# Writes of key parts, gathers on two queues and the order of score products in a first cross attention

### What does this kernel compute?

```python
def _L0_xattn_ref(...):            # x: (2, 128, 128), ctx: (2, 2048, 128)
    q = layernorm(x) @ Wq + bq     # 16 heads of 8
    k = ctx @ Wk + bk
    v = ctx @ Wv + bv
    w = softmax(q k^T / sqrt(8))   # per head, over 2048 keys
    return (w v) @ Wo + bo
...
x = x + _L0_xattn_ref(...)         # then five more parts
```

### Which lines change?

Before, a chunk's three parts are written to DRAM together, one chunk at a time for the first batch (12 transfers); now each part is written by itself, two chunks at a time, as soon as it is complete (6 transfers). The gathers of the odd heads are issued by ScalarE, on its own queue: the first one after the copy of the fifth chunk of values, the other four after the last copy and ahead of its first exponential. On TensorE both score products of a step stand ahead of the maxima product, and `turn_max` stands behind the weighings.

```diff
@@ -95,6 +95,13 @@
         Qpart = {n: work[:, P * (n - 1):P * n].bitcast(BF16) for n in (1, 2, 3)}
         q_dram = nc.dram_tensor("q_parts_dram", (SLOTS, P, B * P), BF16).ap()
         k_dram = nc.dram_tensor("k_parts_dram", (SLOTS, P, B * SK), BF16).ap()
+        by_head = "s (d pair hh) n -> hh (s d) pair n"
+        k_of_head = k_dram.rearrange(by_head, d=8, hh=2)
+
+        def stack_rows(hh):
+
+            return slice(ODD * hh, ODD * hh + STACK)
+
         Qf = sb("Qf", [P, 3, B * P])
         identb = sb("identb", [P, P], BF16)
         mx = sb("mx", [P, NG, 16])
@@ -365,54 +372,49 @@
                 sp.dma_start(ctxT[:, 1024 * i:1024 * (i + 1)], ins["ctxT"][:, 1024 * i:1024 * (i + 1)]
                              ).then_inc(in_ctxT[i], 16)
 
-            def write_keys(first, last):
-
-                for done in ("k1_done", "k2_done", "k3_done"):
-                    sp.wait_ge(s[done], last)
+            def write_keys(part, first, last):
+
+                sp.wait_ge(s[f"k{part}_done"], last)
                 cols = slice(512 * first, 512 * last)
-                for part, slots in SLOTS_K.items():
-                    to = k_dram[slots, :, cols].rearrange("s p k -> p s k")
-                    sp.dma_start(to, Kpart[part][:, None, cols].to_broadcast(list(to.shape))).then_inc(s["k_out"], 16)
-
-            by_head = "s (d pair hh) n -> hh (s d) pair n"
-
-            def rows(hh):
-
-                return slice(ODD * hh, ODD * hh + STACK)
-
-            def gather_keys(first, last, b, n):
+                to = k_dram[SLOTS_K[part], :, cols].rearrange("s p k -> p s k")
+                sp.dma_start(to, Kpart[part][:, None, cols].to_broadcast(list(to.shape))).then_inc(s["k_out"], 16)
+
+            def gather_even(first, last, b, n):
 
                 keys = slice(SK * b, SK * (b + 1))
                 sp.dma_start(Kst[MAXROW:MAXROW + 2, first:last, keys],
                              ins["ones"][:, None, 0:SK].to_broadcast([2, last - first, SK])).then_inc(kst_in[n], 16)
-                for hh in range(2):
-                    sp.dma_start(Kst[rows(hh), first:last, keys],
-                                 k_dram.rearrange(by_head, d=8, hh=2)[hh, :, first:last, keys]).then_inc(kst_in[n], 16)
+                sp.dma_start(Kst[stack_rows(0), first:last, keys], k_of_head[0, :, first:last, keys]
+                             ).then_inc(kst_in[n], 16)
 
             sp.wait_ge(s["q_parts"], 1)
             for part, slots in SLOTS_Q.items():
                 to = q_dram[slots].rearrange("s p n -> p s n")
                 sp.dma_start(to, Qpart[part][:, None, :].to_broadcast(list(to.shape))).then_inc(s["q_out"], 16)
-            write_keys(0, 1)
+            write_keys(1, 0, 2)
+            write_keys(2, 0, 2)
             sp.wait_ge(s["pool_set"], 2)
             sp.wait_ge(s["q_out"], 16 * 3)
             for hh in range(2):
-                sp.dma_start(Qst[rows(hh), :, hh, :, :].rearrange("r pair b q -> r pair (b q)"),
+                sp.dma_start(Qst[stack_rows(hh), :, hh, :, :].rearrange("r pair b q -> r pair (b q)"),
                              q_dram.rearrange(by_head, d=8, hh=2)[hh]).then_inc(kst_in[0], 16)
-            for c in range(1, 4):
-                write_keys(c, c + 1)
+            write_keys(1, 2, 4)
+            write_keys(3, 0, 2)
+            write_keys(2, 2, 4)
+            write_keys(3, 2, 4)
             sp.wait_ge(s["k_zero"], 1)
-            sp.wait_ge(s["k_out"], 16 * 12)
-            gather_keys(0, 2, 0, 0)
+            sp.wait_ge(s["k_out"], 16 * 6)
+            gather_even(0, 2, 0, 0)
             sp.wait_ge(s["pool_set"], 3)
-            gather_keys(2, 4, 0, 1)
-            write_keys(4, 8)
+            gather_even(2, 4, 0, 1)
+            for part in (1, 2, 3):
+                write_keys(part, 4, 8)
             sp.wait_ge(s["pool_set"], 4)
-            gather_keys(4, 8, 0, 2)
+            gather_even(4, 8, 0, 2)
             sp.wait_ge(s["pool_set"], 5)
-            sp.wait_ge(s["k_out"], 16 * 15)
-            gather_keys(0, 4, 1, 3)
-            gather_keys(4, 8, 1, 4)
+            sp.wait_ge(s["k_out"], 16 * 9)
+            gather_even(0, 4, 1, 3)
+            gather_even(4, 8, 1, 4)
             for tile, name in ((wa0, "w_a0"), (wf0, "w_f0"), (wx1, "w_x1"), (wa1s, "w_a1s"), (wf1, "w_f1")):
                 sp.dma_start(tile[:, :], ins[name]).then_inc(s["in_late"], 16)
 
@@ -719,14 +721,14 @@
                 score(n)
                 if n < 4:
                     keep_busy(4, 7)
+                score(n + 1)
                 if n + AHEAD < N:
                     max_scores((n + AHEAD) // 2)
-                score(n + 1)
-                if k == 12 and g + 1 < NG:
-                    turn_max(g + 1)
                 if n >= 2:
                     weigh(n - 2)
                     weigh(n - 1)
+                if k == 12 and g + 1 < NG:
+                    turn_max(g + 1)
                 if k == 4 and g >= 1:
                     turn_out(g - 1)
             for n in range(N - 2, N):
@@ -1084,6 +1086,13 @@
                 act.wait_ge(s["k_psum"], c + 1)
                 act.activation(Kpart[1][:, 512 * c:512 * (c + 1)], banks[:, c % 4, :], ACT.Identity,
                                bias=wx0[:, WX0["bk"]]).then_inc(s["k1_done"], 1)
+
+            def gather_odd(first, last, b, n):
+
+                keys = slice(SK * b, SK * (b + 1))
+                act.dma_start(Kst[stack_rows(1), first:last, keys], k_of_head[1, :, first:last, keys]
+                              ).then_inc(kst_in[n], 16)
+
             act.wait_ge(s["pool_set"], 1)
             V0t = V0[:, 0:B * KT * 144].rearrange("p (t h e) -> p t h e", t=B * KT, h=H)
             for c in range(8):
@@ -1091,6 +1100,18 @@
                 act.activation(V0t[:, 4 * c:4 * c + 4, :, 0:8],
                                banks[:, 4 + c % 2, :].rearrange("p (t h e) -> p t h e", t=4, h=H), ACT.Copy
                                ).then_inc(s["v_done"], 1)
+                if c == 4:
+                    act.wait_ge(s["k_zero"], 1)
+                    act.wait_ge(s["k_out"], 16 * 6)
+                    gather_odd(0, 2, 0, 0)
+            act.wait_ge(s["pool_set"], 3)
+            gather_odd(2, 4, 0, 1)
+            act.wait_ge(s["pool_set"], 4)
+            gather_odd(4, 8, 0, 2)
+            act.wait_ge(s["pool_set"], 5)
+            act.wait_ge(s["k_out"], 16 * 9)
+            gather_odd(0, 4, 1, 3)
+            gather_odd(4, 8, 1, 4)
 
             def copy_out(g):
                 act.wait_ge(s["pv"], KT * (g + 1))
```

### What does the profiler show before the change?

How to read it: one execution, slowest core, us unless ns; L and a number is a source line. 1 busy time by engine, 2 the same in 40 slices (tenths; PEclk the granted TensorE clock), 3 DMA queues, 4 the chain that set the end, 5 groups by cost and what they waited for, 6 DMA issues and landing times.

```text
span 548.8 us, 11474 instructions
## 1 busy us (share of the span) xinstructions
PE 379.2 (69%) x4782; PEld 238.2 (43%) x4782; DVE 411.6 (75%) x888; ACT 188.3 (34%) x351; POOL 169.7 (31%) x207
## 2 busy tenths in 40 slices
PE   5859989999943322885881792549887896772754
PEld 2613434444511211374771451526655655461642
DVE  5648878888237876236897549899999999999736
ACT  2603667777810010234875234121311212111001
POOL 4860003000010000001799717752573393042000
PEclk9979999999976855698995655555555555556667
DMA  6899990000080000000000000000000000000000
GB/s 229 265 254 208 152 195 15 1 3 1 2 342 41 1 1 1 1 1 0 3 3 1 1 1 0 3 0 2 2 1 4 1 2 1 1 3 0 0 0 11
DMA packets 9917, 24.07 MB, mean 44 GB/s; under 512 B 746, under 2 KB 5994, under 8 KB 9482
## 3 DMA queue, kind: packets, MB, share of 16 engines
q1 hardware_dynamic: 9866, 23.35, 16.6%
HBM read 16.53 MB, written 6.82 MB: 43 GB/s over the span
## 4 chain that ended last, share of the span: by engine, by line
DVE 41%; PE 38%; issue 6%; DMA 6%; ACT 5%; POOL 3%; SPq 1%; POOLq 0%; DVEq 0%; ACTq 0%
PE banks L674 5%; PE banks L688 5%; DMA arena<-k_parts_dram 5%; DVE Qf L1679 3%; DVE arena L295 3%; PE banks L650 3%; PE banks L907 2%; DVE u1T L1664 2%; DVE wqk L1682 2%; PE banks L819 2%; PE banks L1042 2%; PE banks L951 1%; PE banks L920 1%; DVE arena L1586 1%; PE banks L879 1%
## 5 line engine op out<-in xcount | busy, mean ns | idle before, releaser
L1338 DVE TENSOR_REDUCE mx<-banks 128x2 f32<-128x1024 f32 x64 | 77.6, 1223 | 26.1 <-PE banks L650 25.0
L1106 ACT ACTIVATE PT<-banks 128x512 f32<-128x512 f32 x128 | 75.2, 597 | 48.4 <-PE banks L674 45.6
L674 PE MATMUL banks<-Qst,arena 128*128 128x256 bf16 x256 | 49.1, 277 | 2.6 <-issue 2.4
L494 POOL TENSOR_TENSOR ctxT<-arena 128x256 f32<-128x256 f32 x16 | 11.6, 731 | 109.1 <-ACT arena L1163 108.3
L688 PE MATMUL banks<-PT,arena 128*32 128x128 f32 x1024 | 42.6, 279 | 0.1
L1586 DVE SCALAR_TENSOR_TENSOR arena<-banks,wa1s,arena 128x254 f32<-128x254 f32 (+2 forms) x72 | 30.7, 474 | 4.0 <-ACT arena L1192 3.1
L650 PE MATMUL banks<-arena,Qst 64*128 64x512 bf16 x128 | 25.4, 393 | 9.8 <-DMA arena<-k_parts_dram 9.8
L688 PEld LDWEIGHTS banks<-PT,arena 128*32 128x32 f32 x1024 | 25.3, 109 | 12.3 <-issue 11.8
L615 PE MATMUL banks<-cst,XN 128*128 128x128 f32 x12 | 3.9, 422 | 36.3 <-DVE XN L1309 36.3
L1042 PE MATMUL banks<-arena,cst 128*128 128x224 f32 (+1 forms) x64 | 16.4, 434 | 16.7 <-ACT arena L1269 13.7
L954 PEld LDWEIGHTS banks<-work,arena 32*64 32x64 f32 x384 | 21.0, 219 | 15.2 <-issue 15.0
(11 more groups left out here) (374 smaller groups left out, 912.6 us busy)
## 6 DMA issues: line engine op xcount, KB each, us to landing
arena<-k_parts_dram SPq DMA_DIRECT2D x6, 768.0 KB
ctxT<-ctxT_dram SPq DMA_DIRECT2D x4, 512.0 KB, 6.7
arena<-ctx_dram SPq DMA_DIRECT2D x1, 2048.0 KB, 7.8
arena<-w_a_dram SPq DMA_DIRECT2D x1, 2048.0 KB, 12.3
k_parts_dram<-arena SPq DMA_DIRECT2D x4, 384.0 KB, 4.1
arena<-k_parts_dram SPq DMA_DIRECT2D x4, 384.0 KB
k_parts_dram<-arena SPq DMA_DIRECT2D x1, 1536.0 KB, 13.0
k_parts_dram<-arena SPq DMA_DIRECT2D x4, 256.0 KB, 4.0
```

The lines of the kernel that those rows point to most:

```text
L674: m = pe.matmul(banks[:, 4 + n % 2, 256 * i:256 * (i + 1)], Kst[:, pair, SK * b + P * k:SK * b + P * (k + 1)], Qst[:, pair, :, b, :], star ...
L1106: act.activation(PT[:, n % 4, :], banks[:, 4 + n % 2, :], ACT.Exp).then_inc(s["probs"], 1)
L1338: dve.tensor_reduce(mx[:, m // 8, 2 * (m % 8):2 * (m % 8) + 2], banks[:, 2 * (m % 2):2 * (m % 2) + 2, :], AX_X, ALU.max).then_inc(s["max_r ...
```

### How fast was the old version?

| | before |
|---|---|
| median of 3 runs | 548.75 us (547.67 to 550.68) |
| profiled execution, its own time | 550.56 us |
| span of its profile | 548.8 us |
| mean granted TensorE clock | 0.72 of full |
| PE, DVE, ACT, POOL busy | 69%, 75%, 34%, 31% |
| chain of waits, by line | score L674 5%, weigh L688 5%, DMA gather of keys 5%, maxima L650 3% |
| L1338 DVE reduction of the maxima | x64, 1223 ns each |
| L1106 ACT exponentials | x128, 597 ns each |
| L650 PE maxima product | 9.8 us of idle time before it, ended by DMA of keys |

### What happened to the run time?

The edit saved 1.4% of the run time.

The changed kernel took 540.11 us (median of 4 runs, 539.54 to 542.21) beside 548.21 us for the kernel before; the ratio is 0.9855, with a 95% interval of 0.9809 to 0.9901. A second measurement, of 12 runs beside 17 of the kernel before, gave 542.83 us for 546.87 and a ratio of 0.9919 (0.9882 to 0.9956). The medians differ by 8.1 us in the first and by 4.0 us in the second, and neither interval reaches 1. 543.8 us was predicted.

The account below looks back on a forecast made before the run. The prediction took TensorE's own pace to bound the first cross attention from 33.6 us, after a wait for the first keys. 548.75 less 4 for the order and 1 for the keys gave 543.8 us, between 539.5 and 549.0.

Parts of the forecast that it names:

- two score products in a row save 0.1 us a step: First cross attention, TensorE: the second score product needs 0.22 us, not 0.32, so the period falls from 1.55 to about 1.45.
- VectorE's load would take 1 us of the 5 back: First cross attention: VectorE, busy 11.2 of 12.8 us a group, loses slack with shorter periods; 1 us off, 4 remain.
- the 5 us: First cross attention: gain of the new order over some 50 periods that still have a maxima product, before VectorE's deduction.
- the first gather would start 3 us earlier: Keys of the first cross attention: six early writes instead of twelve let the first gather start about 3 us earlier.
- the third gather, as it stalls TensorE, would eat most of it: Third gather of keys, landing at 58.7 us, stalls TensorE 1.4 us; most of the earlier start meets this transfer.
- The risk that ScalarE's first exponential would wait for the late writes: ScalarE issues second-batch gathers first, so its first exponential, before at 47.07 us, waits for late writes; 1 us of 3 counted.
- The feared 5 to 6 us: Odd gathers delay late writes 5 to 6 us, TensorE idles, returns at half clock: about 552 us; slower by over 0.5%: 0.08.
- 4 us for the order: First cross attention: TensorE's new order gains 5 us less 1 us for VectorE's load, so 4 us.
- 1 us for the transfers: Keys of the first cross attention: of about 3 us from an earlier first gather, 1 us is counted.

### Why was the prediction right, and where it missed?

The main cause of the gain is TensorE's order in the attention's steps. TensorE was the limit there (busy 12.77 of the 12.83 us of a group of eight steps), and two score products that followed each other needed 0.54 us together instead of 0.32 each. The step fell from 1.55 to 1.44 us. With transfers taken out of the way (only 64 of the 2048 keys of the second batch fetched in both kernels) the old order took 545.43 us and the new one 539.79, on two chips, 0.24% and 1.37% below the kernel before on each; from its first exponential to its last copy the attention took 102.52 us and 97.27 in the traces. The second part of the cause is the second queue of transfers: with the new order alone, all gathers on one queue, the kernel gained only 3.0 us (543.81), because a stop of TensorE grew that the second queue removes. The transfers alone, with the old order, gained nothing (547.28 for 547.41).

**That two score products in a row save 0.1 us a step: right.** It was read from the one place before where they stood together. The reason is the switch between products on all 128 rows and pairs on 64 rows each. When the maxima products were made to use all 128 rows, with order, waits and banks unchanged, the gap before and behind them went: a score product took 0.23 us to the next start instead of 0.32. The page TensorEngine Tiling (Array Packing) of the Trainium skill says, under Key Properties, that changing the tiling mode drains TensorE. The traces agree with such a cost, about 0.1 us for each change.

**That VectorE's load would take 1 us of the 5 back: wrong.** This term was mis-sized. VectorE was busy 11.2 of the 12.8 us of a group, and the group of eight steps still shrank to 12.07 us, with VectorE busy 11.1 of them: by 0.76 or 0.1 for each step, so VectorE held back next to nothing. The row of maxima is now turned behind the weighings, and what TensorE's weight loads waited for it fell from 3.4 to 2.3 us over the attention. From the first exponential to the last copy the order was worth 5.25 us with few keys and 4.8 us with the transfers on two queues (101.79 and 96.99 us), so the 5 us were right as they stood, and 4 was too little.

**That the first gather would start 3 us earlier: wrong.** It was issued 0.9 us earlier, and the first maxima product was only 0.4 us earlier (33.23 for 33.62; in second traces of both kernels 32.82 and 32.94). The DMA engines had a share of 1.04 from 15 to 25 us before the change; the wait for SyncE's issuing was not what ended last, and the same bytes in six writes landed at nearly the same time.

**That the third gather, as it stalls TensorE, would eat most of it: it did not.** With the odd gathers on a second queue the transfers ended at about 71 us instead of 82, and no trace after shows that stall. But a second trace of the kernel before lacked it too, and so did the order alone with all gathers on one queue: the stall of 1.35 us that the prediction reckoned with was a chance of the one execution that it was read from.

**What the prediction did not see: a stop of TensorE behind busy DMA engines.** Before, it stood still for 2.40 us at 73.4 us (1.86 in a second trace) with nothing to wait for in the profile, and behind it the granted clock fell in the second trace, to a mean of 0.72 from 76 to 80 us. With the new order alone it was 3.67 us, with the granted clock at a mean of 0.62 in the 4 us behind it, and the kernel gained only 0.55% (543.81 us). With the same order and idle DMA engines the stop was gone. With the second queue the engines were nearly free when TensorE came to this place (share 0.09 from 71 to 77 us, for 1.04), and the stop was 0.29 us or less. From the first exponential to the last copy, which holds the stop and the slower clock behind it, the old order took 106.5 us in both traces and 102.5 with few keys, 4.0 us less (1.3 of it the third gather's wait in the first trace); the new order took 103.2 and 97.3, 5.9 us less.

The traces point to a fetch of TensorE's instructions. The profile has a queue named "q8 instruction", whose packets are 16 KB each. From 84 to 140 us they came every 9.0 to 9.3 us on average in the six traces with the old order and every 8.4 us in the four with the new one, so they keep TensorE's pace. TensorE always stopped behind the first score matmul after the third turning of the maxima, and it went on 1.4 to 1.6 us after a packet of this queue had landed, however late that was:

| kernel | packet landed | next score matmul | between them | stop |
|---|---|---|---|---|
| before | 74.37 us | 75.84 us | 1.5 us | 2.40 us |
| before, second trace | 72.56 | 74.03 | 1.5 | 1.86 |
| new order alone | 74.43 | 75.84 | 1.4 | 3.67 |
| writes alone changed | 72.75 | 74.27 | 1.5 | 1.44 |
| maxima on full rows | 71.28 | 72.88 | 1.6 | 0.45 |
| changed | 70.47 | 71.98 | 1.5 | 0.29 |
| changed, second trace | 70.43 | 71.93 | 1.5 | under 0.3 |
| transfers alone changed | 70.35 | 72.86 | 2.5 | none |
| old order, few keys | 65.46 | 72.81 | 7.4 | none |
| new order, few keys | 63.98 | 70.79 | 6.8 | none |

With few keys this packet started at 63.1 and 64.5 us, with all keys between 69.1 and 73.0. So it came late where the DMA engines were busy with keys, and with two queues it came just in time. No run moved the instructions themselves to another place, so this rests on the times in ten traces. The page Runtime: NRT & Kernel Launch of the Trainium skill says, under Instruction fetch mechanics, that the sequencer fetches its next block through a DMA queue of its own and that this is mostly hidden. If the stop is such a fetch, up to 3.67 us of it were not hidden here.

**The risk that ScalarE's first exponential would wait for the late writes: right in kind, small in size.** It came at 48.87 us instead of 47.07, because ScalarE first issues gathers that wait for those writes (at 47.84 us), and TensorE waited 1.6 us for it. (Of the kernel before, the prediction had SyncE's wait for these writes end at 46.2 us; the transfer behind it was issued at 46.4.) Against the same order with few keys, whose exponential was at 47.49, the changed kernel's attention ends 1.1 us later. The feared 5 to 6 us did not come.

Do the parts explain the whole? From the first exponential to the last copy the attention took 106.5 us before. Two queues alone made it 101.8, 4.7 us less, and the order under few keys was worth 5.25; together that leaves 96.5, and 97.0 and 96.8 were found in the two traces of the changed kernel. The later first exponential (48.9 for 46.9, means of two) took 2.0 back, so the attention ended 7.6 us earlier in the traces.

The times don't carry all of it. The whole change gave 8.1 us in one measurement and 4.0 in the other, and the transfers alone, 2.8 us earlier in their attention by the trace, gave nothing in time (547.28 for 547.41). Two things are known to blur it. The two traced executions of the kernel before were 2.3 and 1.5 us longer than the medians beside them, those of the changed kernel 0.6 and 0.9 us shorter. And the rest of the program, which is untouched, took 395.2 and 395.1 us in the two traces where the granted clock from 310 to 490 us was 0.50 (before, transfers alone), and 391.8 to 393.7 in the seven where its mean was 0.57 or 0.58 (the tenth trace lies between, 394.8 at 0.52); what sets it there was not tried.

So the forecast of 543.8 us came near in part by luck. It counted 4 us for the order, which is worth about 5 undisturbed and gave 3.0 when it was changed alone, and 1 us for the transfers, which gave nothing alone. The stop, which links the two parts, stood in neither term.

### What carries over to other kernels?

On an engine that is the limit, look at what a neighbour costs as well as at the operation: products of one tiling put side by side save a switch for each pair, and a place in the same trace where they already stand together gives the price. When many transfers share a queue, the value of a second queue may lie in work that names no transfer, such as a stop under "issue" while the DMA share is about 1. Test two halves of a change apart and under a cut that removes the disturbance, or the gain of one half stays hidden by a loss that it causes elsewhere. And take a second trace of the kernel before: the wait of 1.35 us for a gather, read from the first, was not there again.

### What was not expected of the hardware?

- A stop of TensorE of 0.45 to 3.67 us at about 72 us in five traces of four kernels whose gathers, with all keys, went through one queue, and of 0.29 us or less in the traces where the DMA share was 0.33 or less from 71 to 72 us. Where it stopped, TensorE went on 1.4 to 1.6 us after a 16 KB packet of the queue "q8 instruction" had landed.
- A switch between full-row and half-row matmuls, about 0.1 us each.
- A DMA share of about 1 does not say what rate is reached: at 1.02 to 1.05 it was 149 to 195 GB/s in the windows from 50 to 60 and from 60 to 68 us in five traces with all keys on one queue, and 189 to 215 in the three with two queues.
